# Gate and up projections of a mixture of experts: 68 matrix products per unit instead of 72

**Profiler page.** One profiled execution on the slowest core, in us unless ns is written; L12 is line 12 of the kernel. 1 busy time (PEld: TensorE's weight loads), 2 busy tenths in 40 slices (PEclk: granted clock), 3 DMA queues, 4 the chain that ended last, 5 costly groups with the idle time before them and its releaser, 6 DMA issues.

```text
span 756.4 us, 19407 instructions
## 1 busy us (share of the span) xinstructions
PE 685.8 (91%) x7408; PEld 598.6 (79%) x7408; DVE 507.3 (67%) x1008; ACT 396.2 (52%) x834; POOL 391.5 (52%) x592
## 2 busy tenths in 40 slices
PE   0977998899889977999999999999999999999993
PEld 0644777777677766888899988999999999999992
DVE  3967588888877889663377894434666766767640
ACT  0554676776666765444443232223666666566651
POOL 2510687888888866221024251143256667576544
PEclk9989899999999999999999999999999999999997
DMA  9975554555355603867522213325588979878854
GB/s 303 320 254 157 180 180 128 165 167 181 128 144 177 200 31 141 297 231 278 204 80 77 91 56 112 98 59 179 187 240 217 244 230 237 261 224 236 239 128 55
DMA packets 90217, 134.62 MB, mean 178 GB/s; under 512 B 16704, under 2 KB 43840, under 8 KB 90144
## 3 DMA queue, kind: packets, MB, share of 16 engines
q1 hardware_dynamic: 74000, 107.09, 43.2%
q0 software_dynamic: 7168, 17.04, 11.5%
q10 hardware_dynamic: 8976, 9.50, 4.0%
HBM read 92.06 MB, written 33.95 MB: 167 GB/s over the span
## 4 chain that ended last, share of the span: by engine, by line
PE 69%; DVE 8%; ACT 4%; DMA 3%; issue 3%; POOL 2%; SPq 0%; ACTq 0%; POOLq 0%; DVEq 0%
PE psH L1310 31%; PE psY L1330 16%; PE psQ L719 4%; PE ring L736 4%; PE psO L766 3%; PE ring L704 3%; PE ring L730 2%; ACT dec L811 2%; DVE dec L892 2%; PE psT L1290 2%; DMA out<-ystage,sidx 2%; PE psR L1357 1%; DMA xT<-over13l 1%; ACT sq L835 1%; PE psT L1365 1%
## 5 line engine op out<-in xcount | busy, mean ns | idle before, releaser
L1310 PE MATMUL psH<-xh,w13h 128*128 128x256 f32 (+1 forms) x768 | 220.4, 287 | 0.8 <-issue 0.8
L1310 PE MATMUL psH<-xh,w13l 128*128 128x256 f32 (+1 forms) x768 | 215.2, 280 | 0.0
L1310 PE MATMUL psH<-xl,w13h 128*128 128x256 f32 (+1 forms) x768 | 214.8, 280 | 0.0
L1801 POOL TENSOR_TENSOR hl<-sg,hh 128x256 fp32r<-128x256 f32 (+1 forms) x96 | 78.8, 833 | 179.7 <-ACT hh L1433 179.2
L1310 PEld LDWEIGHTS psH<-xh,w13h 128*128 128x128 f32 (+1 forms) x768 | 137.7, 179 | 8.8 <-issue 7.9
L1310 PEld LDWEIGHTS psH<-xl,w13h 128*128 128x128 f32 (+1 forms) x768 | 138.0, 180 | 0.8
L1310 PEld LDWEIGHTS psH<-xh,w13l 128*128 128x128 f32 (+1 forms) x768 | 137.7, 179 | 0.0
L1564 DVE TENSOR_TENSOR sg<-sg,psH 128x256 f32<-128x256 f32 (+1 forms) x96 | 40.0, 416 | 96.4 <-ACT sg L1428 96.3
L892 DVE SCALAR_TENSOR_TENSOR dec<-psQ,dec 128x512 f32<-128x512 f32 x128 | 79.5, 682 | 36.2 <-PE psQ L719 33.3
L1428 ACT ACTIVATE sg<-psH 128x256 f32<-128x256 f32 (+1 forms) x96 | 36.4, 379 | 127.5 <-PE psH L1310 126.9
L811 ACT ACTIVATE dec<-ring 128x512 f32<-128x512 f32 x128 | 71.2, 596 | 19.1 <-PE ring L707 18.6
(11 more groups left out here) (230 smaller groups left out, 1365.6 us busy)
## 6 DMA issues: line engine op xcount, KB each, us to landing
raw<-w13T SPq DMA_DIRECT2D x64, 352.0 KB, 4.7
gcT<-ctxT ACTq DMA_DIRECT2D x8, 1024.0 KB, 8.5
kT<-ctxT SPq DMA_DIRECT2D x16, 512.0 KB, 4.3
ctxs<-ctx SPq DMA_DIRECT2D x16, 512.0 KB, 3.8
xn<-xnorm SPq DMA_DIRECT2D x16, 512.0 KB, 4.2
out<-xres SPq DMA_DIRECT2D x16, 512.0 KB, 4.9
raw<-w2T SPq DMA_DIRECT2D x16, 512.0 KB, 4.1
xres<-x SPq DMA_DIRECT2D x7, 1024.0 KB, 10.4
```

What stands on the lines that cost most here:

```text
L1310: last = nc.tensor.matmul(psH[m][0:n, v, :], w[wp][:, c, col:col + n], x[xp][:, c, :], start=(c == 0 and k == 0), stop=(c == DC - 1 and k ...
L1801: nc.gpsimd.tensor_tensor(hs[u.p][1][0:n, m, :], sg[0:n, m, :], hs[u.p][0][0:n, m, :].bitcast(F32), ALU.subtract).then_inc(hl_ready, 1)
```

**Old kernel.**

| what | value |
|---|---|
| runs | 758.9, 761.21, 760.97 us, median 760.97 |
| profiled execution | 758.18 us, of which the span of the profile is 756.4 |
| TensorE (PE) busy | 685.8 us, 91% of the span |
| VectorE (DVE), ScalarE (ACT), GpSimd (POOL) busy | 507.3, 396.2, 391.5 us |
| granted TensorE clock, mean | 0.984 of full speed |

**Reference program.**

```python
D, I = 512, 352
g = einsum('ecd,eid->eci', buf, W1)          # gate, 16 experts x 256 tokens x 352
u = einsum('ecd,eid->eci', buf, W3)          # up
h = silu(g) * u
out = einsum('eci,edi->ecd', h, W2)
shared = (silu(xt @ Ws1.T) * (xt @ Ws3.T)) @ Ws2.T
```

**Change tried.** Hidden block 2 has 96 gate columns and 96 up columns. Before, each was a product of its own with 96 of 128 columns of the array used. The change lays the columns out anew: 128 "wide" columns hold the 96 up columns and the last 32 gate columns; the other 64 gate columns are "thin". The wide part takes 12 products as before. For the thin part the high and the low weights stand side by side as 128 columns, so that one product with the high tokens gives both high x high (rows 0 to 63) and low x high (rows 64 to 127), and a second one with 64 columns adds high x low to rows 0 to 63: 8 products in place of 12. The two halves are then added outside TensorE: ScalarE copies rows 64 to 127 into a buffer `low`, VectorE adds it to rows 0 to 63 (`thin_sum`), and ScalarE takes the silu in place (`thin_silu`); the silu of the 32 gate columns in the wide part is an instruction of its own. `gated(2)` and `high(2)` move one slot on, behind `split2`.

The thin columns are loaded by a fifth DMA of 128 KB into a buffer of their own (`rawt`) and split by one instruction each on ScalarE and VectorE (`split13t`); the four quarters shrink from 704 to 640 columns. In the routed units quarters 0 and 1 are split in slot 2, quarters 2 and 3 and the thin part in slot 4. TensorE waits for the quarters one by one in the first group of a unit, and for the thin part ahead of its products.

```diff
             def hidden(u, m, v):
-                n, x, w = rows_of[m], xs[u.p], w13[u.slot]
-                first = isinstance(u.q, int) and u.q == 0 and m == 0 and v == 0
+                x, w = xs[u.p], w13[u.slot]
+                fresh = m == 0 and v == 0 and (not u.shared or u.q == 0)
                 if m == 0 and v == 0:
                     pe.wait_ge(xl_ready, 2 * u.q + 2)
-                    if not first:
-                        pe.wait_ge(wh13, DC * u.wset + DC)
-                        pe.wait_ge(wl13, DC * u.wset + DC)
...
-                col = v * FI + m * P
+                if m == FC - 1 and v == 1:
+                    thin(u)
+                    return
+                col = AT_WIDE if m == FC - 1 else (v * (FC - 1) + m) * P
                 for c in range(DC):
-                    if first:
-                        pe.wait_ge(wh13, c + 1)
-                        pe.wait_ge(wl13, c + 1)
+                    if fresh:
+                        pe.wait_ge(wh13, DC * u.wset + c + 1)
+                        pe.wait_ge(wl13, DC * u.wset + c + 1)
...
+            def thin(u):
+                x, out = xs[u.p], psH[FC - 1]
+                if not u.shared or u.q == 0:
+                    pe.wait_ge(wht, u.wset + 1)
+                    pe.wait_ge(wlt, u.wset + 1)
+                for c in range(DC):
+                    nc.tensor.matmul(out[:, 1, :], both13[u.slot][:, c, AT_THIN:AT_THIN + 2 * THIN], x[0][:, c, :],
+                                     start=(c == 0), stop=False, skip_group_check=True)
+                    last = nc.tensor.matmul(out[0:THIN, 1, :], thin13[u.slot][0][:, c, :], x[1][:, c, :], start=False,
+                                            stop=(c == DC - 1), skip_group_check=True)
+                last.then_inc(h_done, 1)
...
 ScalarE:
+            def thin(u):
+                act.wait_ge(h_done, 3 * u.q + FC)
...
+                nc.scalar.activation(low[0:THIN, :], psH[FC - 1][THIN:P, 1, :], ACT.Copy).then_inc(low_ready, 1)
+                nc.scalar.activation(sg[THIN:FLAST, FC - 1, :], psH[FC - 1][FLAST:P, 0, :], ACT.Silu)
+            def thin_silu(u):
+                act.wait_ge(summed, u.q + 1)
+                part = sg[0:THIN, FC - 1, :]
+                nc.scalar.activation(part, part, ACT.Silu).then_inc(sg_ready, 1)
...
+                if after and new_set(u, after):
+                    split13(after, (0, 1))
                 yield
                 silu(u, 1)
...
                 high(u, 1)
                 if after and new_set(u, after):
-                    split13(after)
-                yield
-                silu(u, 2)
-                yield
-                high(u, 2)
+                    split13(after, (2, 3))
+                    split13t(after)
+                yield
+                thin(u)
+                yield
                 if before and new_set(before, u) and after:
                     split2(u)
+                thin_silu(u)
+                high(u, 2)
                 yield
...
 VectorE:
+            def thin_sum(u):
+                dve.wait_ge(low_ready, u.q + 1)
+                nc.vector.tensor_tensor(sg[0:THIN, FC - 1, :], low[0:THIN, :], psH[FC - 1][0:THIN, 1, :],
+                                        ALU.add).then_inc(summed, 1)
...
                 if after and new_set(u, after):
-                    split13(after)
-                yield
-                gated(u, 2)
+                    split13(after, (2, 3))
+                    split13t(after)
+                yield
+                thin_sum(u)
                 yield
                 if before and new_set(before, u) and after:
                     split2(u)
+                gated(u, 2)
                 yield
...
```

More of the change, by code:

```diff
@@ L24 @@
 FLAST = FI - (FC - 1) * P
+THIN, WIDE = 64, FLAST + 32
+AT_WIDE = 2 * (FC - 1) * P
+AT_THIN = AT_WIDE + WIDE
+assert WIDE == P and AT_THIN + THIN == 2 * FI
 HB = B // 2
@@ L1093, in mixture_stage @@
         a = Pools(nc, ctx, sems)
-        raw13 = a.sb("raw13", [P, DC, 2 * FI])
+        raw13 = a.sb("raw13", [P, DC, AT_THIN])
+        rawt = a.sb("rawt", [P, DC, THIN])
         raw2 = a.sb("raw2", [P, FC, D])
-        w13 = [[a.sb(f"w13{p}0", [P, DC, 2 * FI], F32R) for p in "hl"]]
+        both13 = [a.sb("w130", [P, DC, 4 * FI], F32R)]
         w2 = [[a.sb(f"w2{p}0", [P, FC, D], F32R) for p in "hl"]]
@@ L1101, in mixture_stage @@
         idh, idf, none = [a.sb("rt_" + n, [P, 2 * E]) for n in ("idh", "idf", "none")]
-        spare = a.sb("spare", [P, 256])
+        low = a.sb("low", [P, S])
         ystage = a.sb("ystage", [P, 2, D])
@@ L1108, in mixture_stage @@
         xs = [[a.sb(f"x{p}0", [P, DC, S], F32R) for p in "hl"]]
-        at13l = nc.sbuf_base
-        w13l1 = a.sb("w13l1", [P, DC, 2 * FI], F32R)
-        at13h = nc.sbuf_base
-        w13.append([a.sb("w13h1", [P, DC, 2 * FI], F32R), w13l1])
+        at13 = nc.sbuf_base
+        both13.append(a.sb("w131", [P, DC, 4 * FI], F32R))
+        w13 = [[t[:, :, 0:AT_THIN], t[:, :, AT_THIN + 2 * THIN:4 * FI]] for t in both13]
+        thin13 = [[t[:, :, AT_THIN + p * THIN:AT_THIN + (p + 1) * THIN] for p in range(2)] for t in both13]
         xs.append([a.sb(f"x{p}1", [P, DC, S], F32R) for p in "hl"])
@@ L1215, in load13 @@
                     sync.dma_start(raw13[:, c, :], src).then_inc(w_in[c], 16)
-                    if wset == 0:
+                    if wset == 0 and c < DC - 1:
                         yield
+                if wset > 0:
+                    sync.wait_ge(wht, wset)
+                    sync.wait_ge(wlt, wset)
+                sync.dma_start(rawt[:, :, :], d.w13t[wset - 1] if wset > 0 else d.ws13t).then_inc(thin_in, 16)
+                yield
             def load2(wset):
@@ L1433, in high, with split13t, split13 @@
                 nc.scalar.activation(hs[u.p][0][0:n, m, :], sg[0:n, m, :], ACT.Copy).then_inc(hh_high, 1)
-            def split13(u):
-                for c in range(DC):
+            def split13t(u):
+                act.wait_ge(thin_in, 16 * u.wset + 16)
+                nc.scalar.activation(thin13[u.slot][0], rawt[:, :, :], ACT.Copy).then_inc(wht, 1)
+            def split13(u, quarters):
+                for c in quarters:
                     act.wait_ge(w_in[c], 16 * u.wset + 16)
@@ L1531, in scalar @@
                     split0(n)
+                if 3 in pieces:
+                    split13t(early(0))
                 yield
@@ L1571, in split13, with split13t @@
                                             ALU.subtract).then_inc(wl13, 1)
+            def split13t(u):
+                h, l = thin13[u.slot]
+                dve.wait_ge(wht, u.wset + 1)
+                nc.vector.tensor_tensor(l, rawt[:, :, :], h.bitcast(F32), ALU.subtract).then_inc(wlt, 1)
             def split2(u):
@@ L1774, in vector @@
                 split13(early(0), quarters)
+                if 3 in quarters:
+                    split13t(early(0))
                 yield
@@ L2006 @@
     w1, w3, w2 = v["L0_ffn_W1"], v["L0_ffn_W3"], v["L0_ffn_W2"]
+    full = (FC - 1) * P
+    wide = lambda a, b: cat(a[..., 0:full], b[..., 0:full], b[..., full:FI], a[..., full + THIN:FI])
+    thin = lambda a: a[..., full:full + THIN].reshape(a.shape[:-2] + (DC, P, THIN)).swapaxes(-3, -2)
+    w1T, w3T, ws1T, ws3T = w1.transpose(0, 2, 1), w3.transpose(0, 2, 1), v["L0_ffn_Ws1"].T, v["L0_ffn_Ws3"].T
     arrays = {
@@ L2013 @@
         "gate_wT": v["L0_ffn_gate_w"].T, "gate_b": v["L0_ffn_gate_b"].reshape(1, E),
-        "w13T": cat(w1.transpose(0, 2, 1), w3.transpose(0, 2, 1)), "w2T": w2.transpose(0, 2, 1),
-        "ws13T": cat(v["L0_ffn_Ws1"].T, v["L0_ffn_Ws3"].T), "ws2T": v["L0_ffn_Ws2"].T,
+        "w13T": wide(w1T, w3T), "w13t": thin(w1T), "w2T": w2.transpose(0, 2, 1),
+        "ws13T": wide(ws1T, ws3T), "ws13t": thin(ws1T), "ws2T": v["L0_ffn_Ws2"].T,
     }
```

11 lines of the change are left out of this document (8 added, 3 removed).

**Predicted.** TensorE was taken as the bound, busy 91% of the span. 14.1 us for products less 1.0 (router), 0.35 (attention's end) and 0.3 (waits) gave 12.4 off the 760.97 median: 748.6, stated as 748; range 744 to 757.

**Outcome.** Run time went down by 1.6%.

Four runs of the changed kernel took 748.02, 746.12, 749.21 and 748.76 us, median 748.39; the kernel before, beside them, took 758.9, 761.21, 760.97 and once 971.88 us, median 761.09. The ratio, which leaves that slow run out, is 0.9838, 95% interval 0.9804 to 0.9872: 1.6% faster. The profiled execution took 748.02 us, with a span of 746.3, where the kernel before had 758.18 and 756.4. So the spans differ by 10.1 us and the medians by 12.7.

What follows compares the result with a forecast made beforehand.

Steps and rivals of the forecast that it cites:

- Products removed: TensorE's mixture products: four fewer per unit at 0.1175 us each, 0.47 us a unit over 30 units, 14.1 us saved.
- The first rival: TensorE's thin group: each change between 128 and 64 columns stalls the array, 0.80 us a unit, 771.6 by the median; chance 0.13.
- The router's place: VectorE's stretch that TensorE waits for in unit 10: TensorE comes earlier and one addition joins, cost 1.0 us (0 to 2.0).
- The end of the attention: VectorE's split of the last shared quarter, ahead of a piece on the chain: the added thin split costs 0.35 us.
- New waits: TensorE's added waits in each routed unit's first group and ahead of the thin products: 0.3 us, at most 1.6.
- More on ScalarE and VectorE: Small pieces added per unit on both engines, about 0.4 us each, hidden in about 2 us of idle time on each.
- Transfers: One more DMA issue per set on SyncE's queue, DMA engines busy 0.89 instead of 0.86: costed at nothing.
- the prediction's row for such stretching: Within the ScalarE and VectorE round: one split per unit is stretched, 2.42 us against 0.89, which the new order needn't cure.
- The second rival: Routed units: ScalarE and VectorE can't follow, units stay up to 13.6 us, gain falls to 5.4, median 755.6; chance 0.13.
- The third: Shared units 0 to 4: the router's transfers set the pace, 1.9 us less gain, 750.5; chance 0.06 together with no change.

Runs made afterwards that it cites:

- gate_first: Changed kernel with `gated(2)` put ahead of VectorE's share of the split of w2, ScalarE's order kept; median 746.75 us, 0.9833 of the kernel before.
- thin_early: Changed kernel with the split of the thin columns put into the earlier slot, with the first two quarters; median 747.46 us, 0.9850 of the kernel before.
- before68: Kernel before with four products a unit left out and nothing else changed; median 751.71 us, 0.9894 of the kernel before.
- early68: Kernel before with two quarters split early, waits by quarters and four products a unit left out, no thin group; median 744.90 us, ratio 0.9816.
- late_split: Changed kernel with all four quarters and the thin columns split in the later slot; median 760.25 us, 1.0020 of the kernel before.
- gate_thin: Changed kernel with `gated(2)` ahead of VectorE's split of w2 and the thin columns split in the earlier slot; median 746.04 us, ratio to before 0.9811.
- high_first: Changed kernel with block 2's small pieces, `gated(2)` and `high(2)` ahead of the split of w2 on ScalarE and VectorE; median 750.02 us, ratio to before 0.9864.
- stage_first: Changed kernel with the split of w2 on ScalarE and VectorE behind the staging of the previous unit's results; median 755.86 us, ratio to before 0.9938.

**Why the prediction was right, and where it was not.**

The number, 748 by the median, met 748.39, in part by luck. The sum behind it is less good than that: 12.4 us off the profiled execution would be 745.8, and it took 748.02. The medians moved by 12.7 because the profiled execution of before lay 2.9 us below its median and that of the changed kernel only 0.4 below. By the traces the sum is 2.3 us too large, which is about what the late fetches cost.

*Products removed: right.* The thin group in TensorE's timeline, which answers to the earlier trace rows:

```profile
605.34 0.28 PE L1333 MATMUL psH<-xh,w 128*128 128x256 f32 x1
605.46 0.28 PE L1335 MATMUL psH<-xl,w 128*64 128x256 f32 x1
605.57 0.28 PE L1333 MATMUL psH<-xh,w 128*128 128x256 f32 x1
605.69 0.28 PE L1335 MATMUL psH<-xl,w 128*64 128x256 f32 x1
...
606.15 0.28 PE L1335 MATMUL psH<-xl,w 128*64 128x256 f32 x1
606.27 0.40 PE L1354 MATMUL psY<-w2h,hh 128*128 128x512 f32 x1
```

The eight distances from 605.34 to 606.27, where `back` starts, are 0.116 us each, 128 and 64 columns in turn. The first rival is refuted: a change costs nothing, where it needed 0.06. TensorEngine Tiling (Array Packing), § Key Properties, in the Trainium skill, says that a change of the tiling mode drains the array; here no time is lost at a change of width. The remark in the Trainium skill, PSUM — Partial Sum Buffer, § The four PSUM rules, that float32r matmuls force the full column group, agrees with that. What the extra time at the switches of the earlier trace rows is, no run here shows. Per unit the gain was 0.46 in the shared units (5.79 with the router's 0.7 put back, over 14) and 0.44 in the routed ones, for 0.47.

*The router's place: right, 0.3 too dear.* TensorE waits 1.7 us there, where I said about 2.

*The end of the attention: not decided.* Unit 2 starts 0.09 us earlier, where 0.12 followed, but that start varies by over 3 us between traces that have the same work ahead of it (324.0 to 327.6), so the agreement is luck.

*New waits: no trace of them.* No wait of TensorE on a split of weights is in its list. The 2.87 against 2.82 of the earlier trace rows, from which I took their upper price, was misread: both are first blocks of a routed unit, with the same waits ahead. In the kernel before, the first block takes 2.85 to 2.87 us in the even units and 2.82 to 2.84 in the odd ones; in the changed kernel 24 products take 2.87 or 2.88 in the one kind and 2.81 in the other.

*More on ScalarE and VectorE: this step failed in its last sentences.* I wrote that `gated(2)` and `high(2)` behind `split2` are waited for by `back` and by "GpSimd's `rest(2)`, in front of the next indirect DMAs", and put `stage` "about where it was". It was: 2.8 us into the unit where it was 3.07. What I left out was to follow it on, through the scatters and the fetches to their landing, and to set that against TensorE's transposes, which moved from 16.4 to 15.9. *Transfers,* "I cost this at nothing; a late fetch of tokens would show as a wait of TensorE ahead of its transposes": it did show, and the price is 2.3 us (199.15 to 196.84 when either `gated(2)` or the thin split is moved). The step treated the landing as a matter of DMA load; the experiments show that the place of VectorE's pieces ahead of staging decides it. Both moves do more than bring staging forward (to 1.6 and 2.4 us): in the changed kernel the second fetch takes 1.56 to 1.65 us to issue in every other unit from 19 to 27, and in `gate_first` and `thin_early` 1.02 to 1.04 in all. Which of the two, the earlier start or the shorter issues, saves the fetch was not parted.

Part of why these pieces last as long as they do stands in the timeline of VectorE and GpSimd in the changed kernel:

```profile
660.02 1.44 POOL L1864 TENSOR_TENSOR hl<-sg,hh 128x256 fp32r<-128x256 f32 x2
...
673.98 1.44 POOL L1864 TENSOR_TENSOR hl<-sg,hh 128x256 fp32r<-128x256 f32 x2
...
662.08 0.41 DVE L1628 TENSOR_TENSOR w<-rawt,w 128x256 fp32r<-128x256 f32 x1
...
673.70 2.00 DVE L1628 TENSOR_TENSOR w<-rawt,w 128x256 fp32r<-128x256 f32 x1
```

The thin split takes 0.41 us when GpSimd has finished its subtractions (at 661.46) and 2.00 when these run beside it (673.98 to 675.42). The Trainium skill, SBUF — State Buffer, § Who interferes with whom, says that a VectorE instruction with two inputs in SBUF contends with GpSimd instructions that read SBUF; the rows agree. I had costed the thin split at 0.42, so the prediction's row for such stretching should have been used for it too. That the stretching is what decides the late fetches was not tested by itself, and the rows speak against it as the whole cause: ahead of the unit at 637.03, whose fetch is late, the thin split takes 0.41 us (at 635.20), and after the 2.00 at 673.70 no transposes wait; in `gate_first` the thin split takes 0.41 every time, but there staging is earlier for another reason as well.

*The second rival* was closer than its 0.13. Its condition, that ScalarE and VectorE can't follow, is met by `before68` (13.57). The sign that it names, TensorE idle ahead of its transposes, showed in the changed kernel three times, but there the fetch is what came late. By `before68` and `early68` the early split together with the waits by quarters is a condition of the gain in the routed units; the prediction priced the first at nothing and the second at 0.3 us of cost. In `late_split`, which keeps the waits by quarters alone, TensorE doesn't wait for weights either, but staging slips to 4.3 us. *The third* fell: the shared units gave 5.79 where 5.6 was forecast.

**What to carry to other kernels.**

When the bounding engine is made shorter, write down for each input it waits for when it lands within the unit and when it is wanted, by the same clock, and subtract the saving and what the change puts ahead of the input's issue: here the tokens had 0.95 us at their slowest, the shorter unit took 0.5 of it, and a later issue and a longer landing took another 0.95. Follow the chain of a fetch back through every queue it stands in (scatter, staging, last elementwise piece): the cure was one elementwise piece ahead of a 1.9 us split, or one small split a slot earlier, not an earlier place in the DMA queue. Parts that do nothing alone for a routed unit (13.57 with either) can still be worth all of it together (13.1).

**What was not expected of the hardware.**

In the routed units of the changed kernel the products with the second slot of weights follow each other at 0.119 to 0.120 us and those with the first at 0.117 (24 in 2.87 and in 2.81 us). With the second slot moved by 32 bytes and the second token buffer by 64, they follow at 0.118 in the even units and 0.119 to 0.120 in the odd ones. So the place of either operand goes with 2 to 3% of a product's distance.

In the stretch around the router's wait (439.6 to 457.5) the granted clock of TensorE was 1.00 in the traces of the changed kernel (wait of 1.7 us), of `thin_early` (1.9 us) and of `gate_thin` (1.9 us), and 0.90, so for a part at the lower level of 1.2 GHz, in those of `high_first`, `gate_first`, `late_split` and `stage_first` (1.9 us each); in these units 4 to 16 take 1.4 to 1.6 us longer. So of six kernels with the same wait four lost the clock and two did not; what tips it is open.
